# Second attention layer: order at a pass change, two row buffers, a mask made in place, and the last slab in four pieces

### What does this kernel compute?

```python
x = _layernorm(x + _L0_gnn_ref(adj, x, L0_gnn_Ws, L0_gnn_a), axis=-1)

h = (x @ W.T).reshape(n, H, HEAD_DIM)              # H = 4, HEAD_DIM = 32
e = e_src[:, None, :] + e_dst[None, :, :]
e = leaky_relu(e, negative_slope=0.2)
e = where((adj == 0)[:, :, None], -inf, e)
alpha = softmax(e, axis=1)
out = einsum('ijh,jhd->ihd', alpha, h).reshape(n, -1)

x = _layernorm(x + out, axis=-1)
```

### What does the change do?

In passes of kind STEADY the lean blocks stand at 4, 6, 9, 11, 14 in place of 1, 4, 7, 10, 13. The second mask is written over the edge bytes, and the buffer `neg` is gone. In block 1 of a pass the second half of the banks is taken out ahead of the second mask and of `leave`. The row buffer `x_sb` is doubled, with a semaphore for each; the residual of pass `p` is loaded at block 12 of pass `p` in place of block 2 of pass `p + 1` (the last pass's too), and the store of a CLOSING pass is issued at block 2 in place of block 0. The first block has two tiles on ScalarE in place of three. The last slab is finished in four pieces of 4 row tiles: the first three are normalised on ScalarE, the last on VectorE, and each is stored by itself.

```diff
-LEAN_BLOCKS = {STEADY: (1, 4, 7, 10, 13), SPLITTING: (3, 8, 13), CLOSING: (3, 8, 13)}
+LEAN_BLOCKS = {STEADY: (4, 6, 9, 11, 14), SPLITTING: (3, 8, 13), CLOSING: (3, 8, 13)}
+LAST_PIECES = 4
...
-        neg = sb("neg", [P, JB * rows], I8)
-        x_sb = sb("x_sb", [P, IT, P], FP32)
+        x_sb = [sb(f"x_sb{i}", [P, IT, P], FP32) for i in range(2)]
+        shift = sb("shift", [P, IT], FP32)
...
         def act_count(g):
+            if g == 0:
+                return 2
             return 3 if g % nb in THIRD_ON_ACT[kind_of(g // nb)] else 2
...
             def load_residual(p):
                 s, k = passes[p]
-                if p:
-                    sp.wait_ge(y_stored, 16 * p)
-                sp.dma_start(x_sb[:, :, columns(s)],
-                             row_tiles(x1, k)[:, :, columns(s)]).then_inc(x_in, 16)
+                if p > 1:
+                    sp.wait_ge(y_stored[p % 2], 16 * (p // 2))
+                sp.dma_start(x_sb[p % 2][:, :, columns(s)],
+                             row_tiles(x1, k)[:, :, columns(s)]).then_inc(x_in[p % 2], 16)
...
+            def store_last(p):
+                _, k = passes[p]
+                for i in range(LAST_PIECES):
+                    if i < LAST_PIECES - 1:
+                        sp.wait_ge(piece_ready, i + 1)
+                    else:
+                        sp.wait_ge(y_ready, p + 1)
+                    sp.dma_start(row_tiles(out, k)[:, piece(i), :],
+                                 x_sb[p % 2][:, piece(i), :]).then_inc(y_stored[p % 2], 16)
...
-                if c == 0 and p > 1 and kind_of(p - 2) == CLOSING:
+                if c == 2 and p > 1 and kind_of(p - 2) == CLOSING:
                     store(p - 2)
-                if c == 2 and p > 1:
-                    load_residual(p - 1)
-            store(len(passes) - 2)
-            load_residual(len(passes) - 1)
-            store(len(passes) - 1)
+                if c == nb - 4 and p:
+                    load_residual(p)
+            last = len(passes) - 1
+            store(last - 1)
+            store_last(last)
...
-            take_low(len(passes) - 1, 0, BANKS)
+            last = len(passes) - 1
+            take_low(last, 0, BANKS)
+            for k in range(LAST_PIECES - 1):
+                act.wait_ge(shift_ready, k + 1)
+                for i in range(IT)[piece(k)]:
+                    done = nc.scalar.activation(x_sb[last % 2][:, i, :], x_sb[last % 2][:, i, :],
+                                                ACT.Identity, bias=shift[:, i:i + 1],
+                                                scale=rstd[:, i:i + 1])
+                done.then_inc(piece_ready, 1)
...
-                    nc.vector.tensor_tensor(neg[:, :].bitcast(I32),
-                                            mask[g % MASKS][:, :].bitcast(I32),
-                                            edge[g % EDGES][:, :].bitcast(I32),
+                    words = edge[g % EDGES][:, :].bitcast(I32)
+                    nc.vector.tensor_tensor(words, mask[g % MASKS][:, :].bitcast(I32), words,
                                             ALU.bitwise_xor).then_inc(neg_ready, 1)
...
+            def finish_last(p):
+                before = slabs - 1
+                for k in range(LAST_PIECES):
+                    mine = piece(k)
+                    take_out(p, mine.start // per_bank, mine.stop // per_bank)
+                    scale(p, mine)
+                    join(mine)
+                    divide(mine)
+                    add_residual(p, mine)
+                    if k:
+                        shift_of(before, k - 1)
+                    row_stats(p, mine.start, mine.stop)
+                    row_moments(mine.start, mine.stop)
+                dve.wait_ge(rstd_ready, before + LAST_PIECES)
+                normalise(p, piece(LAST_PIECES - 1).start, IT)
...
                 if g + 1 < blocks:
                     compare(g + 1)
+                if p and c == 1:
+                    take_out(p - 1, BANKS // 2)
                 other_branch(g)
                 for s, q in splits_at(p, c, split_begin, 2):
                     leave(s, q)
-                if p and c == 1:
-                    take_out(p - 1, BANKS // 2)
                 if p:
                     finish_step(p - 1, c)
-            take_out(len(passes) - 1)
-            for c in range(nb):
-                finish_step(len(passes) - 1, c)
+            finish_last(len(passes) - 1)
...
-            for k in range(slabs):
+            pieces = [slice(0, IT)] * (slabs - 1) + [piece(k) for k in range(LAST_PIECES)]
+            for k, mine in enumerate(pieces):
                 pool.wait_ge(spread_ready, k + 1)
-                nc.gpsimd.tensor_tensor(rstd[:, :], spread[:, :], minus_half[:, :],
+                nc.gpsimd.tensor_tensor(rstd[:, mine], spread[:, mine], minus_half[:, mine],
                                         ALU.pow).then_inc(rstd_ready, 1)
...
-                            last = nc.tensor.matmul(banks[b][:, below_at:below_at + C], lhs(neg),
+                            last = nc.tensor.matmul(banks[b][:, below_at:below_at + C], lhs(edges),
                                                     below, start=False, stop=end,
```

More of the change, by code:

```diff
@@ L965, in attend_heads @@
         rest_ready, split_ready = sem("rest_ready"), sem("split_ready")
-        x_in, y_ready, y_stored = sem("x_in"), sem("y_ready"), sem("y_stored")
+        x_in = [sem(f"x_in{i}") for i in range(2)]
+        y_ready, y_stored = sem("y_ready"), [sem(f"y_stored{i}") for i in range(2)]
+        piece_ready, shift_ready = sem("piece_ready"), sem("shift_ready")
         spread_ready, rstd_ready = sem("spread_ready"), sem("rstd_ready")
@@ L1013, in of_bank, with piece @@
             return tile[:, b * per_bank:(b + 1) * per_bank]
+        def piece(i):
+            size = IT // LAST_PIECES
+            return slice(i * size, (i + 1) * size)
         def splits_at(p, c, begin, offset):
@@ L1067, in store @@
                 sp.dma_start(row_tiles(to, k)[:, :, columns(s)],
-                             x_sb[:, :, columns(s)]).then_inc(y_stored, 16)
+                             x_sb[p % 2][:, :, columns(s)]).then_inc(y_stored[p % 2], 16)
+            def store_last(p):
[7 more added lines that the diff above has]
+                                 x_sb[p % 2][:, piece(i), :]).then_inc(y_stored[p % 2], 16)
             load_residual(0)
@@ L1078, in _ @@
                     store(p - 1)
-                if c == 0 and p > 1 and kind_of(p - 2) == CLOSING:
+                if c == 2 and p > 1 and kind_of(p - 2) == CLOSING:
                     store(p - 2)
-                if c == 2 and p > 1:
-                    load_residual(p - 1)
-            store(len(passes) - 2)
-            load_residual(len(passes) - 1)
-            store(len(passes) - 1)
-            sp.wait_ge(y_stored, 16 * len(passes))
+                if c == nb - 4 and p:
[3 more added lines that the diff above has]
+            store_last(last)
+            for i in range(2):
+                stores = sum(p % 2 == i for p in range(last)) + (last % 2 == i) * LAST_PIECES
+                sp.wait_ge(y_stored[i], 16 * stores)
         @block.scalar
@@ L1204, in take_out, with scale @@
                                             ALU.add).then_inc(bank_out, 1)
-            def scale(p):
+            def scale(p, mine=slice(0, IT)):
                 s, k = passes[p]
[L1208 to L1215, removed]
@@ L1217, in divide @@
-            def divide(p):
-                link(nc.vector.tensor_tensor(total[:, :, 0:d], total[:, :, 0:d],
-                                             inv[:, :].unsqueeze(2).broadcast_to([P, IT, d]),
-                                             ALU.mult))
-            def add_residual(p):
+                tiles_here = range(IT)[mine]
+                factor = (L.factors[:, s, k * IT + mine.start:k * IT + mine.stop, 0, :].unsqueeze(3)
+                          .broadcast_to([P, len(tiles_here), 2, W]))
@@ new lines, in scale, with join @@
+                dve.wait_ge(bank_out, p * BANKS + mine.stop // per_bank)
+                link(nc.vector.tensor_tensor(sums[:, mine, :, :], sums[:, mine, :, :], factor,
+                                             ALU.mult))
+            def join(mine=slice(0, IT)):
+                link(nc.vector.tensor_tensor(total[:, mine, :], total[:, mine, :],
+                                             sums[:, mine, L.below, :], ALU.subtract))
+                link(nc.vector.reciprocal(inv[:, mine], total[:, mine, d]))
@@ L1223, in add_residual, with divide @@
+            def divide(mine=slice(0, IT)):
+                size = [P, mine.stop - mine.start, d]
+                link(nc.vector.tensor_tensor(total[:, mine, 0:d], total[:, mine, 0:d],
+                                             inv[:, mine].unsqueeze(2).broadcast_to(size),
+                                             ALU.mult))
+            def add_residual(p, mine=slice(0, IT)):
                 s, k = passes[p]
```

(44 more changed lines are left out.)

### What did one profiled run look like?

How to read it: one execution, slowest core, us unless ns; L and a number is a source line. 1 busy time by engine, 2 the same in 40 slices (tenths; PEclk the granted TensorE clock), 3 DMA queues, 4 the chain that set the end, 5 groups by cost and what they waited for, 6 DMA issues and landing times.

```text
span 2438.3 us, 104845 instructions
## 1 busy us (share of the span) xinstructions
PE 2322.8 (95%) x49481; PEld 2310.9 (95%) x49481; DVE 2203.1 (90%) x2167; ACT 2177.8 (89%) x1623; POOL 39.0 (2%) x23
## 2 busy tenths in 40 slices
PE   5999999999999999679999999999999999999996
PEld 5899999999999999579999999999999999999996
DVE  7999898988888888588999999999999999899987
ACT  6998888888888888399999999999999999999984
POOL 0000000000000000000000000000000000000001
PEclk8999999999999999989999999999999999999998
DMA  6899999999999999345777677776777776676664
GB/s 259 333 376 379 378 386 368 390 367 387 372 377 378 377 381 357 111 157 178 230 225 226 199 234 227 214 225 217 224 219 228 219 219 217 217 236 232 213 208 138
DMA packets 367711, 663.07 MB, mean 272 GB/s; under 512 B 63472, under 2 KB 326448, under 8 KB 347824
## 3 DMA queue, kind: packets, MB, share of 16 engines
q1 hardware_dynamic: 367280, 656.37, 76.5%
HBM read 577.51 MB, written 78.81 MB: 269 GB/s over the span
## 4 chain that ended last, share of the span: by engine, by line
PE 73%; ACT 15%; DVE 4%; issue 4%; DMA 1%; POOL 0%; POOLq 0%; SPq 0%; DVEq 0%; ACTq 0%
PE l_banks L840 33%; PE l_bank L1333 20%; PE l_bank L1330 11%; ACT slots L1100 10%; PE l_bank L1323 4%; PE l_bank L1326 4%; ACT l_mask L539 3%; DVE slots L1176 1%; DVE slots L1185 1%; ACT l_edge L548 1%; PE l_banks L881 1%; ACT values L559 1%; DVE slots L630 1%; DMA slots<-edge_bytes 1%; ACT values L1111 0%
## 5 line engine op out<-in xcount | busy, mean ns | idle before, releaser
L1330 PE MATMUL l_bank<-values,slots 128*128 128x66 f16 x12288 | 1096.2, 192 | 27.8 <-DVE slots L1185 15.5
L1330 PEld LDWEIGHTS l_bank<-values,slots 128*128 128x128 fp8e4 x12288 | 1082.9, 98 | 31.3 <-DVE slots L1185 15.7
L1333 PE MATMUL l_bank<-values,slots 128*128 128x132 f16 x12288 | 1098.8, 221 | 5.8 <-issue 5.7
L1333 PEld LDWEIGHTS l_bank<-values,slots 128*128 128x128 fp8e4 x12288 | 1086.0, 97 | 6.8 <-issue 6.3
L840 PE MATMUL l_banks<-values,l_mask 128*128 128x129 f16 x8192 | 931.0, 220 | 21.9 <-DVE l_neg L663 21.3
L840 PE MATMUL l_banks<-values,l_neg 128*128 128x129 f16 x8192 | 930.8, 220 | 0.0
L1185 DVE SCALAR_TENSOR_TENSOR slots<-slots 128x2048 int32<-128x2048 int32 x256 | 586.0, 2289 | 78.0 <-ACT slots L1100 36.4
L840 PEld LDWEIGHTS l_banks<-values,l_mask 128*128 128x128 fp8e3 (+1 forms) x8192 | 633.2, 98 | 24.5 <-DVE l_neg L663 23.8
L1100 ACT ACTIVATE slots<-rows,spare 128x2048 int8<-128x2048 f32 x330 | 629.9, 1989 | 14.1 <-PE l_bank L1333 11.9
L539 ACT ACTIVATE l_mask<-rows,first_t_neg 128x1024 int8<-128x1024 f32 x512 | 546.1, 1138 | 106.7 <-PE l_banks L840 106.6
L1100 ACT ACTIVATE slots<-l_s_rows,spare 128x2048 int8<-128x2048 f32 x330 | 631.4, 1992 | 10.0 <-PE l_bank L1333 9.0
(11 more groups left out here) (113 smaller groups left out, 929.7 us busy)
## 6 DMA issues: line engine op xcount, KB each, us to landing
slots<-adj SPq DMA_DIRECT2D x128, 2048.0 KB, 11.2
slots<-edge_bytes SPq DMA_DIRECT2D x512, 512.0 KB, 4.8
edge_bytes<-l_next_edge SPq DMA_DIRECT2D x128, 512.0 KB, 5.8
rows<-score_rows SPq DMA_DIRECT2D x8, 1024.0 KB, 8.5
l_s_rows<-score_rows SPq DMA_DIRECT2D x8, 1024.0 KB, 8.5
project_feat_t<-x_t SPq DMA_DIRECT2D x8, 512.0 KB, 6.8
rows<-score_rows SPq DMA_DIRECT2D x8, 512.0 KB, 11.2
l_x_sb<-x SPq DMA_DIRECT2D x8, 512.0 KB, 10.6
```

What stands on the lines that cost most here:

```text
L1330: nc.tensor.matmul(banks[b][:, below_at:below_at + C], lhs(edges), below, start=begin and within == 0, stop=False, skip_group_check=True)
L1333: last = nc.tensor.matmul(banks[b][:, below_at:above_at + C], lhs(pos), both, start=False, stop=end, skip_group_check=True)
```

### How long did it take before?

| | us |
|---|---|
| median of 3 executions (lowest, highest) | 2434.01 (2433.87, 2440.65) |
| the profiled execution's own time | 2440.04 |
| its span in the profile | 2438.3 |
| TensorE busy in the span | 2322.8 |
| VectorE busy | 2203.1 |
| ScalarE busy | 2177.8 |
| second layer's matmuls, first to last start | 1042.7 to 2417.2 |

### Faster or slower?

The edit hardly moved the run time (+0.32%).

The changed kernel takes 2444.72 us (median of 10 executions), the kernel before 2435.15 us in the same comparison. The ratio is 1.0032 with a 95% interval of 1.0022 to 1.0043: slower by about 8 to 10 us, where 13 us less were forecast. The ten executions of the changed kernel lie between 2439.4 and 2449.3 us.

A forecast was written before the change was run, and what follows sets the result against it. TensorE was taken to bound the second layer, with VectorE and ScalarE close behind. Steady pass changes 3, closing passes 4, first block 1 and tail 5 sum to 13 us saved, giving 2421 us, range 2412 to 2432.

The forecast's parts named there:

- Tail: From last matmul to end, 21 us: finishing the last slab in pieces shortens statistics, GpSimd wait and normalising, saving 5 us.
- First block: Ahead of the second layer's first block TensorE waits 15.5 us; the change gives about 1 us of it.
- Steady pass changes: In block 1 the xor no longer splits the take-out; eight steady passes can give at most 6 us, 3 taken.
- Closing passes: Issuing the store two blocks later frees edge loads queued behind it, for which VectorE waits; 4 us taken.
- only its gaps and the tail can be won: Second layer: TensorE is busy 84 to 85 of 85.9 us, so only its gaps and the tail offer gains.
- the 10.7 us of "issue" at lean blocks: Second layer: one of TensorE's named waits, which the prediction called small, at lean blocks; 10.7 us.
- The way to end slower: Steady lean blocks: two xors within three blocks overrun mask buffers 2 to 3 us a pass; about 2443 us; slower 0.06.

### Why was the prediction wrong?

The main cause of the slower time is that TensorE runs out of instructions in the middle of blocks. Its code comes by DMA in packets of 16384 bytes, about one block's worth (256 instructions), fetched about one packet ahead. All 33 stalls over 0.4 us inside blocks of the changed kernel stand at the boundary between two packets, and each ends 1.2 to 1.5 us after a packet lands. In eight of the sixteen passes, the steady ones, the change put lean blocks, whose matmuls are shorter, at 4 and 6 and at 9 and 11. They use up code faster (3.87 us for 256 instructions in place of 5.64), and they stand just where the 1 MB load of the score rows and, newly, the residual load keep the DMA engines busy. What a block takes beyond its undisturbed time, 5.64 us or 3.87, is called excess here. Over the eight steady passes the excess at blocks 5 to 7 rose from 5.6 to 19.7 us and at blocks 11 to 13 from 3.7 to 11.3. With the score rows loaded four blocks earlier and nothing else changed, blocks 5 to 7 had 1.2 us of excess and the kernel took 2430.4 us. Moving only the boundary between packets, with 32 or 64 tiny matmuls ahead of the layer, took the same kernel from 2444.7 to 2466.0 or to 2424.6 us.

- **Tail, 5 us forecast** (finishing the last slab in four pieces). Right in size: from the last matmul to the end 21.1 us became 15.5. Two errors cancel in it. VectorE was to need some 3 us a piece and to end its last statistics up to 1 us earlier than before; it needs 3.65 us, and they end 1.1 us later (10.8 us after the last matmul in place of 9.7). On the other side the last store is a quarter as large and takes 2.5 us in place of 4.2, which the forecast had not counted. The other two terms came out as forecast: normalising 1.11 us in place of 4.19, the wait for GpSimd 1.12 in place of 3.02.
- **First block, 1 us forecast** (two tiles on ScalarE in place of three). Small but right in kind: the layer's first matmul came 2.6 us earlier, of which 0.7 us were already there at the end of the first layer, so about 2 us are the change's.
- **Steady pass changes, 3 us forecast** (the second half of the banks is taken out ahead of the xor). The mechanism was right and the size too low: the excess at block 0 went from 7.8 to 0.3 us over the eight passes (in the kernel before with 64 tiny matmuls ahead of the layer it was 4.1, so it varies), and with the lean blocks back at their old places it was 0.4, so it is not the new places that give it. The forecast had taken the idle time of whole stretches, less 1 us, as the most that could be won (6 us), and halved it because VectorE and ScalarE have little slack. The time at block 0 alone would have given it.
- **Closing passes, 4 us forecast** (the store issued two blocks later, so that edge loads do not queue behind it). The step "VectorE then waits up to 1.83 us for edges ... that stretch left TensorE idle for 5 us" joined two things that the trace does not join. The long stop in that stretch of the kernel before stood at matmul 63 of block 14, in the middle of a block that had its mask, with "issue" as its releaser (2.42 us, up to 2320.67): a code packet again. The store did have a part in it, by another way than forecast: it was issued at 2312.97 and took 8.0 us to land, the DMA share was 1.00, and the code packet started only at 2318.48, 5.1 us after the boundary before it. The excess at block 14, over the four closing passes, went from 5.0 to 1.2 us, but the residual load, moved to block 12, put 3.2 us on block 10, and the closing passes together gained 0.5 us.
- **The step that failed** is the premise "only its gaps and the tail can be won", with the 10.7 us of "issue" at lean blocks counted as a small, fixed thing. It was not fixed: in the middle of blocks "issue" was 13.9 us before and 32.1 after, and only 2.8 of the 10.7 us are of this kind; the other 7.9 stand ahead of block 8 in the passes that are not steady and hardly changed (7.0). Nothing in the sum stood for what the new places of the lean blocks and the new place of a load would do to it, and that is 21.7 us (14.1 + 7.6) against 15.6 us of gains (7.5 + 0.5 + 2 + 5.6). The difference, 6.1 us, is that of the two profiled spans; of the further 3.5 us between the medians (9.6 in all) there is no profile.
- **The way to end slower** that was named, steady lean blocks too close together, pointed at the right edit and nearly at the right time (2443 us), and named the wrong mechanism: that two xors within three blocks make the masks late. That the time came near is luck. The masks for blocks 6 and 7 were ready while TensorE stood, and with the same order of lean blocks but the score rows loaded four blocks earlier the excess at blocks 5 to 7 was 1.2 us and the kernel took 2430.4 us (ratio to the kernel before 0.9981). With the lean blocks alone put back it also took 2430.4 us; with the residual load alone put back, 2436.7 us.

With 64 tiny matmuls ahead of the layer in both kernels, the change is worth 11 us (2435.6 to 2424.6), near the 13 forecast, though not by the forecast's terms alone. Of the 13.8 us between these two profiled executions the tail gives 5.6, the earlier start 2.0 and block 0 of the steady passes 4.1; the rest is mostly code stalls, which at this boundary happen to cost the changed kernel less. So the gains that were forecast are real, and what the code stalls add or take depends on where the boundary falls.

Two things stay open. That a packet's request goes out about when TensorE's queue passes the previous boundary is inferred from the start times (0 to 5.2 us after it); no run measures the request itself. And the three forecasts for moved boundaries missed, one of them in its direction too (2450 us for 2466.0 with 32 matmuls, 2450 for 2424.6 with 64, 2427 for 2435.6 with 64 in the kernel before). For the 64 in the changed kernel the trace gives a reason: once the boundary of block 5 stands ahead of matmul 33, where SyncE issues the load of the score rows, the packet for block 6 is not late. The sizes were not followed up: each late packet shifts all that comes after it, so stalls at a new boundary cannot be summed from those at the old one.

### What carries over to other kernels?

In a long unrolled kernel that is bound by TensorE, take "issue" gaps in the middle of a run of matmuls seriously: see whether they are a constant number of instructions apart, and which bulk DMA runs when they occur. Before stretches of short matmuls are moved, look at what the DMA queues do at the new place, and put large loads beside long matmuls. And compare two versions of such a kernel at more than one boundary (a few dummy matmuls ahead of the loop), since the boundary alone was worth 41 us of 2440 in the changed kernel, more than any part of the change.

### What did the runs show of the hardware?

- Code reaches TensorE in packets of 16384 bytes on a DMA queue of its own (387 packets, 6.34 MB, one for about 256 instructions), and it executes past a boundary 1.2 us or more after the packet lands. Beside a 1 MB load at a DMA share of 0.93 a packet started 5.2 us after the boundary before it, beside a 1 MB store at a share of 1.00 it was 5.1 us; the median over the changed kernel's second layer was about 1.8 us.
- A stall of 2.80 us in a dense run of matmuls took the granted clock from 1.00 to 0.50 (from 2.4 to 1.2 GHz) for the stretch from 1941.3 to 1944.7 us, where matmuls of 66 columns came 55 ns apart in place of 30. The same came after stalls of 2.73 us in pass 9 and 1.96 us in pass 8; after one of 1.67 us in pass 6 the clock stayed at 1.00.
- Adding 64 matmuls made the kernel 20 us faster, and adding 32 made it 21 us slower.
